# Attention keys and values of the first scale from a product with tokens on partitions, and a combining stage inside the experts' block

### Which function is being tuned?

```python
def _L0_conv_ref(x, qkv_w, qkv_b, dw3_w, dw3_b, pw3_w, pw3_b, dw5_w, dw5_b, pw5_w, pw5_b, proj_w, proj_b):
    ...
    def _relu_linear_att(qkv):
        B, C, H, W = qkv.shape
        qkv = qkv.reshape(B, -1, 3 * DIM, H * W)
        q = jax.nn.relu(qkv[:, :, :DIM])
        k = jax.nn.relu(qkv[:, :, DIM:2 * DIM])
        v = qkv[:, :, 2 * DIM:]
        v = jnp.concatenate([v, jnp.ones_like(v[:, :, :1])], axis=2)
        vk = jnp.einsum('bhdn,bhen->bhde', v, k)
        out = jnp.einsum('bhde,bhen->bhdn', vk, q)
        out = out[:, :, :-1] / (out[:, :, -1:] + EPS)
        return out.reshape(B, -1, H, W)
    qkv = _conv(x, qkv_w, qkv_b)
    s3 = _conv(_conv(qkv, dw3_w, dw3_b, groups=C3, pad=1), pw3_w, pw3_b, groups=HEADS)
    s5 = _conv(_conv(qkv, dw5_w, dw5_b, groups=C3, pad=2), pw5_w, pw5_b, groups=HEADS)
    multi = jnp.concatenate([qkv, s3, s5], axis=1)
    att = _relu_linear_att(multi)
    return _conv(att, proj_w, proj_b)

def _L0_ffn_ref(x, gate_w, gate_b, w1, w2, w3):
    ...
    top_probs, top_idx = jax.lax.top_k(probs, 2)
    top_probs = top_probs / jnp.sum(top_probs, axis=-1, keepdims=True)
    dispatch = jnp.sum(jax.nn.one_hot(top_idx, n_experts, dtype=x.dtype) * top_probs[..., None], axis=-2)
    ...
    return jnp.einsum('bseo,bse->bso', expert_out, dispatch)
```

### What does the change do?

For the first scale, keys and values no longer come from transposes of att. TensorE multiplies a 128-token piece of xn (as the stationary operand) by a 128x256 weight matrix `wkv`, so that tokens come out on partitions; two pieces fill one PSUM bank. VectorE adds the bias (`kvb`, the same for all partitions) while it moves the bank to tok, and ScalarE clips the keys in place. The queries still come from att. The output of the division is written to `sd` instead of xn, so that xn stays until the next image's keys and values are made, and `center` is read from the router's copy. The combining's instructions are moved to the end of each engine's program in the experts' block, with buffers and semaphores of their own and the PSUM banks y0 and y1; the block `combine` is removed (of it only the first lines are shown).

```diff
@@ -72,7 +72,7 @@
 K_OCTET, BASE = (1, 2, 0, 1), (0, DIM, 0, DIM)
 K_OUT, FREE_OCTET = (2, 2, 0, 0), (1, 0, 3, 2)
 UNITS = 3 * HG
-TR_FIRST, TR_UNITS = (0, 2 * HG, 3 * HG), 5 * HG
+TR_FIRST, TR_UNITS = (0, HG, 2 * HG), 4 * HG
 PITCH = W + 2
 PADLEN = (H + 4) * PITCH
...
@@ -340,7 +340,7 @@
             pool.wait_ge(self.sent_again[k], 16 * NT // 2)


-ATTENTION_CONSTS = [("center", P), ("mean_of", P), ("wq", HG * P), ("projw", 3 * C), ("bias", 3 * HG), ("blocks", 4 * HG),
+ATTENTION_CONSTS = [("wkv", 2 * C), ("kvb", 2 * C), ("mean_of", P), ("wq", HG * P), ("projw", 3 * C), ("bias", 3 * HG), ("blocks", 4 * HG),
                     ("eps", 2), ("floor", 3 * HG), ("projb", 1), ("keep", 3 * HG)]

...
         for name, n in ATTENTION_CONSTS:
             part[name], at = consts[:, at:at + n], at + n
-        center, mean_of, wq, eps, projb, blocks = (
-            part[n] for n in ("center", "mean_of", "wq", "eps", "projb", "blocks"))
+        wkv, kvb, mean_of, wq, eps, projb, blocks = (
+            part[n] for n in ("wkv", "kvb", "mean_of", "wq", "eps", "projb", "blocks"))
         bias = part["bias"].rearrange("p (s g) -> p s g", s=3)
         floor, keep = (part[n].rearrange("p (s g) -> p s g", s=3) for n in ("floor", "keep"))
         bias_ps = sb("bias_ps", [P, 3, HG])
...

-        den, rden, out = sq, rs[:, :], xn[:, :].rearrange("p (j n) -> p j n", j=2)
+        den, rden, out = sq, rs[:, :], sd
         xc_ps, var_ps, proj_ps, cv0, cv1, tr0, tr1, gram_ps = mem.banks("ps_a")
         router = Router(nc, sems, mem, ident, d, scratch[0], weights, owner)
         cv, tr = [cv0, cv1], [tr0, tr1]
+        center = router.rhs[:, 0:C]

         norm_banks = [(xc_ps, var_ps), (tr0, tr1)]
         nd_banks = [norm_banks, [(xc_ps, var_ps), (cv0, cv1)], [(xc_ps, var_ps), (cv0, cv1)]]
...
         qkv_done, pad_ready = sig("qkv_done", 8), sig("pad_ready", 8)
         rep_in = [sig(f"rep_in{g}", REP_BYTES) for g in range(HG)]
+        kv_ready = sig("kv_ready", HG)
...
         def tr_at(s, hg, k):

-            return TR_FIRST[s] + (hg if s == 1 else 2 * hg + k)
+            return TR_FIRST[s] + (2 * hg + k if s == 2 else hg)
...
                     nd_done.wait(dve, i, 0 if s == 1 else 2)
                     dve.tensor_scalar(att[:, slot_of(odd, s), hg, j * HALF:(j + 1) * HALF], cv[u % 2][:, :], bias[:, s, hg:hg + 1],
                                       floor[:, s, hg:hg + 1], ALU.add, ALU.max).then_inc(relu_ready.sem, 1)
+
+                def keys_and_values(i, r):
+
+                    tr_done.wait(dve, i, r + 1)
+                    gram_done.wait(dve, i, 0)
+                    dve.tensor_tensor(tok[:, 2 * r:2 * r + 2, :, 0:P], tr[r % 2][:, :].rearrange("p (t o c) -> p t o c", t=2, o=2),
+                                      kvb.rearrange("p (o c) -> p o c", o=2)[:, None, :, :].broadcast_to([P, 2, 2, C]), ALU.add).then_inc(kv_ready.sem, 1)

                 def masks(i, s):

...

                         b = i if s == 0 else i + 1
                         xn_ready.wait(dve, b, 2)
-                        qkv_done.wait(dve, b, 8)
                     dve.reciprocal(rden, den[:, j, :]).then_inc(rden_ready.sem, 1)
                     rden_ready.wait(dve, i, n + 1)
                     proj_done.wait(dve, i, n - 1)
...
                 relu0(0, 0, True)

                 def turn(i, odd, first, last):
+                    for r in range(HG):
+                        keys_and_values(i, r)
                     if not first:
                         divide(i - 1, 2, 1, False)
                         add(i - 1, 2, 0)
...
                         else:
                             to = tok[:, 4 * k:4 * k + 4, :, 0:P].rearrange("p t o (h g e) -> p t o h g e", g=HG, e=DIM)[:, :, :, :, hg]
-                            at = (K_OUT if s else K_OCTET)[hg]
+                            at = K_OUT[hg]
...
                         act.dma_start(rep[HD3 * dx:HD3 * (dx + 1), 0, h, :],
                                       pad[SLOT * h + BASE[0]:SLOT * h + BASE[0] + HD3, 0, dx:dx + PADLEN]).then_inc(rep_in[0].sem, 16)

+                def relu_keys(i, r):
+                    kv_ready.wait(act, i, r + 1)
+                    act.activation(tok[:, 2 * r:2 * r + 2, 0, 0:P], tok[:, 2 * r:2 * r + 2, 0, 0:P], ACT.Relu).then_inc(tok_ready.sem, 1)
+
                 def turn(i, first, last):
-                    to_sbuf(i, 0, 0)
-                    to_sbuf(i, 0, 1)
+                    relu_keys(i, 0)
+                    relu_keys(i, 1)
                     if not first:
                         denominator(i - 1, 2, 1, False)
-                    to_sbuf(i, 0, 2)
-                    to_sbuf(i, 0, 3)
+                    relu_keys(i, 2)
+                    relu_keys(i, 3)
                     if not first:
                         router.deviation(act, i - 1, 0, gram_ps)
                     denominator(i, 0, 0, last)
...
                 def to_tokens(i, s, hg, slot, last_turn):
                     if hg == 0:

-                        if s == 0:
-                            xn_ready.wait(pe, i, 2)
-                        elif s == 1 and not last_turn:
+                        if s == 1 and not last_turn:
                             xn_ready.wait(pe, i + 1, 2)
                         elif s == 1:
                             out_ready.wait(pe, i, 2)
                     for k in range(1 if s == 1 else 2):
                         n = tr_at(s, hg, k)
-                        if s == 0:
-                            relu0_ready.wait(pe, i, hg + 1)
-                        else:
-                            relu_ready.wait(pe, i, 3 * hg + (1 if s == 1 else k + 2))
+                        relu_ready.wait(pe, i, 3 * hg + (1 if s == 1 else k + 2))
                         tok_ready.wait(pe, i, n - 1)
                         for t in range(4):
                             last = pe.matmul(tr[n % 2][:, t * P:(t + 1) * P].rearrange("p (o h e) -> p o h e", o=4, h=4), att[:, slot, hg, (4 * k + t) * P:(4 * k + t + 1) * P],
                                              ident[:, :].rearrange("p (h o e) -> p o h e", o=4, e=DIM), start=True, stop=True, is_transpose=True)
                         last.then_inc(tr_done.sem, 1)
+
+                def keys_and_values(i, r):
+
+                    xn_ready.wait(pe, i, 2)
+                    tok_ready.wait(pe, i, r - 1)
+                    for q in range(2):
+                        t = 2 * r + q
+                        last = pe.matmul(tr[r % 2][:, q * 2 * C:(q + 1) * 2 * C], xn[:, t * P:(t + 1) * P], wkv, start=True, stop=True)
+                    last.then_inc(tr_done.sem, 1)

                 def gram(i, s):
                     if s == 0 and i == 0:
...
                 def apply(i, s, j, slot, last_turn):

                     n = 2 * s + j
+                    if s == 0:
+                        relu0_ready.wait(pe, i, HG)
                     if s == 1:
                         relu_ready.wait(pe, i, UNITS)
                     w2_ready.wait(pe, i, 2 * (s + 1))
                     if s == 1 and not last_turn:
                         (xn_ready if j == 0 else pad_ready).wait(pe, i + 1, 1 if j == 0 else 8)
                     elif s == 0 and j == 1:
-                        tok_ready.wait(pe, i, 8)
+                        tok_ready.wait(pe, i, HG)
                     else:
                         out_ready.wait(pe, i, n - 1)
                         den_ready.wait(pe, i, n - 1)
...

                 def turn(i, odd, first, last):
                     s0, s1, s2 = (slot_of(odd, s) for s in range(3))
-                    to_tokens(i, 0, 0, s0, last)
-                    to_tokens(i, 0, 1, s0, last)
+                    keys_and_values(i, 0)
+                    keys_and_values(i, 1)
                     if not first:
                         project(i - 1, 1, 1)
                         apply(i - 1, 2, 1, slot_of(1 - odd, 2), False)
-                    to_tokens(i, 0, 2, s0, last)
-                    to_tokens(i, 0, 3, s0, last)
+                    keys_and_values(i, 2)
+                    keys_and_values(i, 3)
                     if not first:
                         project(i - 1, 2, 0)
                     gram(i, 0)
...

-def gated_experts(nc, sems, passed, ident, rows, results, owner, w12, w3):
+class Combine:
+
+
+    GROUP, AHEAD = 4, 4
+
+    def __init__(self, nc, sems, mem, ident, X, results, weights, banks):
+        GROUP, AHEAD = self.GROUP, self.AHEAD
+        self.ident, self.X, self.weights, self.banks = ident, X, weights, banks
+        self.y = mem.sb("yin", [P, AHEAD, GROUP, TOP, C])
+        self.scaled, self.total = mem.sb("scaled", [P, GROUP, C]), mem.sb("total", [P, 2, GROUP, C])
+
+        def sig(s, per):
+            return Sig(nc, sems, f"k0_{s}", per)
+
+        self.y_in = [sig(f"y_in{p}", 16) for p in range(AHEAD)]
+        self.scaled_ready, self.total_ready = sig("scaled_ready", AHEAD * GROUP), sig("total_ready", AHEAD * GROUP)
```

(129 more changed lines are left out.)

### Where does the old version spend its time?

One profiled execution on the slowest core, in us unless ns is written; L12 is line 12 of the kernel. 1 busy time (PEld: TensorE's weight loads), 2 busy tenths in 40 slices (PEclk: granted clock), 3 DMA queues, 4 the chain that ended last, 5 costly groups with the idle time before them and its releaser, 6 DMA issues. The chain is left out here.

```text
span 1953.8 us, 43521 instructions
## 1 busy us (share of the span) xinstructions
PE 1569.7 (80%) x16068; PEld 862.5 (44%) x16069; DVE 1076.9 (55%) x2219; ACT 708.2 (36%) x1609; POOL 439.4 (22%) x443
## 2 busy tenths in 40 slices
PE   4999999999999999817999965756889896168882
PEld 2243434343434343314666643532555554146662
DVE  3356565656565657543444426605989757525553
ACT  2032323232322222113443325432878677423330
POOL 1000303030303030332555553000000004714442
PEclk8999999999999999958999985877899898579996
DMA  8745454636363636402222215313021110112225
GB/s 292 183 128 160 104 146 99 143 96 146 92 144 87 155 83 159 152 22 61 74 74 72 68 30 188 87 42 72 3 47 25 46 29 31 36 59 61 88 68 186
DMA packets 116358, 187.59 MB, mean 96 GB/s; under 512 B 21881, under 2 KB 87437, under 8 KB 113123
## 3 DMA queue, kind: packets, MB, share of 16 engines
q1 hardware_dynamic: 94456, 136.89, 27.9%
q0 software_dynamic: 15696, 43.58, 6.8%
q10 hardware_dynamic: 6042, 4.81, 0.9%
HBM read 74.97 MB, written 56.01 MB: 67 GB/s over the span
## 5 line engine op out<-in xcount | busy, mean ns | idle before, releaser
L805 PE MATMUL attention_ps_a<-moe_big,attention_tap 120*32 120x512 f32 x3328 | 377.9, 608 | 4.4 <-DMA moe_big<-attention_pad 4.4
L805 PEld LDWEIGHTS attention_ps_a<-moe_big,attention_tap 120*32 120x32 f32 x3328 | 115.2, 109 | 254.9 <-issue 249.2
L334 POOL DMA_INDIRECT rows<-attention_r_xt,attention_r_slot x128 | 125.6, 982 | 382.2 <-DVE attention_r_slot L291 246.2
L550 DVE RECIPROCAL attention_rs<-attention_sq 128x512 f32<-128x512 f32 x48 | 160.7, 3348 | 43.3 <-ACT attention_sq L703 42.5
L1170 POOL DMA_INDIRECT results<-gated_y,gated_dest x144 | 140.9, 979 | 150.3 <-issue 77.3
L1976 PE MATMUL sample_ps_s<-sample_arena 64*32 64x64 f32 (+1 forms) x6144 | 120.6, 249 | 43.1 <-DVE sample_arena L1869 27.2
L1922 ACT ACTIVATE sample_arena<-sample_arena,sample_own 128x1024 f32<-128x1024 f32 x128 | 140.3, 1155 | 40.4 <-DVE sample_arena L1857 40.2
L1048 PE MATMUL gated_ps_x<-moe_big,gated_xT 128*128 x296 | 142.5, 605 | 9.3 <-issue 6.0
L527 DVE TENSOR_SCALAR attention_att<-attention_ps_a,attention_consts 128x512 f32<-128x512 f32 x96 | 77.6, 808 | 130.7 <-PE attention_ps_a L805 116.3
L1976 PEld LDWEIGHTS sample_ps_s<-sample_arena 64*32 64x32 f32 (+1 forms) x6144 | 104.1, 110 | 91.5 <-issue 91.2
L1139 DVE TENSOR_TENSOR gated_hid<-gated_gate,gated_ps_x 128x256 f32<-128x256 f32 x148 | 60.8, 420 | 147.7 <-ACT gated_gate L1106 136.7
(11 more groups left out here) (262 smaller groups left out, 2544.3 us busy)
## 6 DMA issues: line engine op xcount, KB each, us to landing
moe_big<-attention_pad SPq DMA_DIRECT2D x630, 114.8 KB
rows<-in_zeros POOLq DMA_DIRECT2D x12, 1225.5 KB, 12.5
gated_xin<-rows SPq DMA_DIRECT2D x38, 258.0 KB, 2.8
k_yin<-results SPq DMA_DIRECT2D x16, 512.0 KB, 4.6
sample_image<-xrows SPq DMA_DIRECT2D x32, 256.0 KB, 4.8
moe_big<-in_moe_w SPq DMA_DIRECT2D x3, 2048.0 KB
limited_xin_e<-rows SPq DMA_DIRECT2D x9, 650.0 KB, 4.5
X<-in_x SPq DMA_DIRECT2D x8, 512.0 KB, 6.3
```

Of the source, the lines that this page charges most:

```text
L334: pool.indirect_dma_start(self.rows, bass.IndirectOffsetOnAxis(ap=self.slot[:, b % 2, j, t:t + 1], axis=0), self.xt[:, (b + (j if b == B - ...
L550: dve.reciprocal(rden, den[:, j, :]).then_inc(rden_ready.sem, 1)
L805: last = pe.matmul(cv[u % 2][SLOT * h:SLOT * (h + 1), :].rearrange("p (y x) -> p y x", y=n_rows), (tap5 if k else tap3)[:, 4 * hg + h, dy, :],
```

### How long did it take before?

| | us |
|---|---|
| time, median of 3 runs (lowest to highest) | 1957.91 (1951.04 to 1958.17) |
| the profiled execution: its own time | 1955.73 |
| the profiled execution: span | 1953.8 |
| busy TensorE | 1569.7 (80%) |
| busy VectorE | 1076.9 (55%) |
| busy ScalarE | 708.2 (36%) |
| busy GpSimd | 439.4 (22%) |

### What was predicted before the run?

The prediction took VectorE to set the pace at the attention's image handovers. Its terms summed as 1957.9 + 27 - 3 = 1982 us, put at 1980 us for possible slack, 8 times in 10 between 1964 and 1991 us.

### Did it help?

Slower: a run takes 2.1% more time than it did.

| | before | after |
|---|---|---|
| time, median (lowest to highest) | 1956.62 us (1951.04 to 1958.17) | 1997.06 us (1992.86 to 2004.35) |
| ratio to before, 95% interval | | 1.0213 [1.0195, 1.0231] |
| span of the profiled execution | 1953.8 us | 1991.0 us |
| last convolution of the attention begins at | 801.3 us | 843.0 us |
| last scatter's end to the first load of the combining | 4.9 us | 2.2 us |

The kernel became slower by 2.1%, 40 us. The attention accounts for it: its last convolution begins 41.7 us later.

A forecast was written before the change was run, and what follows sets the result against it.

The forecast's parts named there:

- VectorE, not TensorE, bounds the handover: Between attention images: VectorE's add and reciprocal follow without a gap, while TensorE stands idle 1.52 us before the last projection.
- TensorE gains next to nothing from the transposes' removal: Attention, TensorE: 32 transposes an image go (1.06 us for eight); eight products of 256 columns come, some 4 us an image.
- the four adds, with the loop: Handover, VectorE: adds at least 2.5 us an image, plus a bubble of over 1 us; 3.8 us for each of seven, +27 us.
- The slack: Anywhere the cited rows don't show: may take up some of the added time; sum 1982 us, prediction 1980 us.
- this was the whole cost of the attention: Attention: the seven handovers' +27 us was the only loss there that the sum counted.
- the combining gives 2 to 3 us back: End of the experts' block: the first load can go out about 2.2 us after the last scatter, saving 2 to 3 us.
- longer constants cost under 1 us: Constants of the changed kernel: being longer, they cost under 1 us.

### Why the direction was right and the size wrong

The main cause of the slowdown: four adds on VectorE, put into the handover between images where VectorE already set the pace, delay each of seven handovers by 3.9 us, 27 us in all; behind the waits that they give TensorE its granted clock stood at 0.50 in place of 1.00 for short stretches in six of the seven, which costs another 14 us; the moved combining gives a few us back. With the adds taken away (ScalarE moved the products itself and the bias was left out) and the rest of the change kept, the kernel took 1.0005 [0.9993, 1.0017] of the time before, in place of 1.0213 [1.0195, 1.0231].

- **That VectorE, not TensorE, bounds the handover** was right. Before, its add at 343.96 us, its reciprocal at 344.56 us and what follows led without a gap to the projection at 349.38 us. With TensorE's new products kept and VectorE's adds removed, the stretch from an image's qkv products to its first convolution was 40.2 to 40.3 us, the old value.
- **That TensorE gains next to nothing from the transposes' removal** was right. A product of 256 columns took 0.49 us where 0.5 us was forecast, so eight take 3.9 us, against 4.2 us for 32 transposes (1.06 us for eight). And what it gained couldn't show, because TensorE waited for VectorE anyway.
- **That the four adds, with the loop in which the third product waits until VectorE has added and ScalarE has clipped the first block, cost 3.8 us a handover, 27 us in all,** was right where the clock stayed up: 3.88 us from the first add to the reciprocal, of which 1.31 us are waits for TensorE's later products (1.14 + 0.17 us). With TensorE kept busy by products that nobody reads, all seven handovers took 44.1 us, 3.9 us more than before. The slack for which the forecast went from its sum of 1982 down to 1980 us didn't show in any of them.
- **That this was the whole cost of the attention** was the step that failed. The sum took every duration on TensorE at the speed that the old trace showed, and had no term for the clock. TensorE now waited 2.92 us for the clipped keys and 2.17 us (1.52 us before) ahead of the last projection, and after these waits, though not after each of them, the granted clock stood at 0.50 for a few us. Four of the new products then took 3.65 in place of 1.97 us, which lengthened VectorE's own wait by 1.7 us (2.05 + 0.95 in place of 1.14 + 0.17), and the first 24 records of the convolution took 4.5 in place of 3.0 us. In the last four handovers that is about 3 us each. Filling the waits with products that nobody reads brought the attention's last convolution forward by 13.8 us and the ratio to 1.0130 [1.0111, 1.0149]. 27 us and 14 us are the 41 to 42 us by which the attention grew.
- **That the combining gives 2 to 3 us back** agrees with the runs. The gap between the last scatter and the first load fell from 4.9 to the forecast 2.2 us, and with the combining alone moved the kernel took 0.9979 [0.9966, 0.9992] of the time before, a gain between 1.6 and 6.7 us.
- **That longer constants cost under 1 us** agrees with the traces: the first image's qkv products began at 25.16 us before, 25.15 us with only the combining moved, and 25.76 to 25.93 us in the three traces with the longer constants.

The time of 1997 us lies above the range, whose upper end of 1991 us stood 11 us above the point and left no room for the clock's 14 us. The Trainium skill, "TensorE: Matmul & The Clock Gate", Part 1, says that a gate lets TensorE's clock through at full or at half rate by how busy the engine has been of late. The traces agree: 1.00 in all handovers before, 0.50 after waits of 2.92 and 2.17 us in six of the seven after, and 1.00 again in all when those waits were filled.

Open is why the clock fell in some handovers and not in others with the same waits: the handover of image 1 to 2 kept 1.00 throughout, those of images 0 and 2 lost it once, the last four twice. The single traces also differ by some us in stages that the change doesn't touch, so a few us of the total aren't assigned.

### What carries over to other kernels?

Before work moves off a busy engine, ask at the place of the change which engine ends the wait there: here TensorE was busy 80% of the span, but VectorE paced the handover, and the 2.57 us put on it came out as delay in full, plus 1.31 us of bubbles in a two-bank loop over three engines. When a change lengthens TensorE's waits, add a term for the clock: here the products behind a wait took up to 1.85 times their old duration (3.65 in place of 1.97 us), and because VectorE waited for them, most of that was delay of the handover too. The repair that the runs point to is to keep the pacing engine out of it: with ScalarE moving the products and without the bias, the handover was as short as before. That takes the loss away and gains nothing (1.0005 of the time before), and no run here kept the bias without VectorE.

### What did the runs show of the hardware that was not expected?

Behind TensorE waits as short as 2.92 and 2.17 us the granted clock stood at 0.50 in six of seven handovers, and in one it stayed at 1.00 with the same waits. The handovers before the change, whose longest wait was the 1.52 us ahead of the projection, never lost it, nor did those with VectorE's adds taken away, where that wait was 1.70 us. Products without any use made the changed kernel faster, from 1.0213 to 1.0130 of the time before.
